# Attention scores in a ring of five PSUM banks, with one accumulator bank and evenly spread projections

### What is the reference?

```python
q, k, v = [(xn @ w.T).reshape(B, S, H, D).transpose(0, 2, 1, 3) for w in (wq, wk, wv)]
q_mag, k_mag = softplus(q), softplus(k)
q_embed = stack([q_mag * cos(qp), q_mag * sin(qp)], -1).reshape(B, H, S, 2 * D)
k_embed = stack([k_mag * cos(kp), k_mag * sin(kp)], -1).reshape(B, H, S, 2 * D)
attn = softmax(einsum('bhsd,bhtd->bhst', q_embed, k_embed) / D ** 0.5)
att_out = einsum('bhst,bhtd->bhsd', attn, v).transpose(0, 2, 1, 3).reshape(B, S, C) @ wo.T
# ffn: three rounds of out = out + coupling * twist(out),
# coupling from gelu(out @ w1), gelu(. @ w2), gelu(. @ w3), sigmoid(. @ w4) and a global net
```

### What was edited?

The scores go to a ring of five 512-wide PSUM banks. A step is now two key blocks by 512 queries; its two matmuls (`sa` and `sb`) take the next two banks of the ring, wait each for its own bank's earlier reader, and `sa` of the next step stands in the order right behind `sb` of this one. Where the two banks are the last and the first of the ring, the exponential is two of 512. `pt` has four buffers. One accumulator bank collects 8 steps; the first V product of a group is put off by one step. Projection matmuls are spread without the burst of four at each group's start, and some VectorE work moves to other steps. (The `clock` bookkeeping in the order decides nothing.)

```diff
+RB = 5
...
+    def step_key(s, n):
+
+        j, i = n // 64, n % 64
+        return (s, j, i // 8 % 2, i // 16, i % 8)
+
     def pv(s, n, turns):
-        j, i = n // 64, n % 64
-        key = (s, j, i // 16 % 2, i // 32, i % 16)
-        if i % 16 == 0:
+        key = step_key(s, n)
+        if key[4] == 0:
             o.add("pvstart", *key[:4], bank="pv0")
-            o.uses["pv1"] = o.uses.get("pv1", 0) + 1
         o.add("pv", *key)
-        if i % 16 == 15:
+        if key[4] == 7:
             o.add("evac", *key[:4])
-            if key[2]:
-                turns.append((s, j, key[3]))
+            if key[2] and key[3] % 2:
+                turns.append((s, key[1], key[3] // 2))
 
     def attention(s, lead, pace):
-
-        turns = []
...
+        o.add("sa", *step_key(s, 0))
...
-                for r, i in enumerate((9, 10, 11, 27)):
+                for r, i in enumerate((11, 11, 19, 27)):
                     side.setdefault(i, []).append(("ktab", s, j + 1, r))
             if 1 <= j < 5:
-                for c, i in enumerate((20, 52)):
+                for c, i in enumerate((36, 52)):
                     side.setdefault(i, []).append(("gcsum", s, 2 * (j - 1) + c))
...
-            mm = [k for k, st in enumerate(fills) if st[0] in ("qk", "v")]
-            total, given, pos, held = len(mm), 0, 0, []
+            total, given, pos, held = sum(st[0] in ("qk", "v") for st in fills), 0, 0, []
             marks = [(-1, 0)] + (pace if j == 0 else []) + [(59, total)]
             for i in range(64):
                 n = j * 64 + i
-                o.add("score", s, j, i // 16 % 2, i // 32, i % 16)
-                ahead = 0
-                while i % 16 == 2 and ahead < 4 and given < total and n > 2:
-                    if fills[pos][0] in ("qk", "v"):
-                        given += 1
-                        ahead += 1
-                    turn_then_put(fills[pos])
-                    pos += 1
+                clock["pe"] = max(clock["pe"], ends[n - 2] + 0.15) + 0.22
+                o.add("sb", *step_key(s, n))
+                clock["act"] = max(clock["act"], clock["pe"] + 0.3) + 0.925
+                ends[n] = clock["act"]
+                if n + 1 < NP * 64:
+                    clock["pe"] += 0.22
+                    o.add("sa", *step_key(s, n + 1))
                 if n >= 2:
-                    pv(s, n - 2, turns)
+                    owed.append(n - 2)
+                    if (n - 2) % 8:
+                        while owed:
+                            pv(s, owed.pop(0), turns)
+                            clock["pe"] += 0.24
...
-                if j == NP - 1 and i % 16 == 6 and turns:
+                if j == NP - 1 and i % 32 == 5 and turns:
                     turn()
-                target = total
+                need = 0
                 for (i0, n0), (i1, n1) in zip(marks, marks[1:]):
                     if i0 < i <= i1:
-                        target = n0 - (n0 - n1) * (i - i0) // (i1 - i0)
-                while given < target or (pos < len(fills) and fills[pos][0] not in ("qk", "v")):
-                    if fills[pos][0] in ("qk", "v"):
+                        need = n0 - (n0 - n1) * (i - i0) // (i1 - i0)
+                if i >= 59:
+                    need = total
+                while pos < len(fills):
+                    st = fills[pos]
+                    if st[0] in ("qk", "v"):
+                        starts = st[-1] == 0
+                        if turns and starts and i % 32 >= 4:
+                            turn()
+                        if given >= need:
+                            break
                         given += 1
-
-                    if fills[pos][0] == "rope" and i % 16 in (14, 15, 0):
-                        held.append(fills[pos])
+                    pos += 1
+                    if st[0] == "rope" and i % 8 in (7, 0):
+                        held.append(st)
                     else:
-                        turn_then_put(fills[pos])
-                    pos += 1
-                while held and i % 16 not in (14, 15, 0):
+                        give(st)
+                while held and i % 8 not in (7, 0):
                     put(held.pop(0))
             for st in held + fills[pos:]:
                 put(st)
-        for n in (NP * 64 - 2, NP * 64 - 1):
+        for n in owed + [NP * 64 - 2, NP * 64 - 1]:
             pv(s, n, turns)
...
-            pace = [(9, 8), (25, 24)]
+            pace = [(7, 8), (28, 24)]
...
-            pace = [(1, 8), (13, 32), (27, 48)]
+            pace = [(1, 8), (7, 32), (28, 48)]
...
-    pt = [R(f"pt{i}", "pt", i * 2 * K, SQC, BF16) for i in range(3)]
+    pt = [R(f"pt{i}", "pt" if i < 3 else "ex", i % 3 * 2 * K, SQC, BF16) for i in range(4)]
...
-    ps_s = [nc.alloc_psum_tensor(f"ps_s{i}", [128, 1024], F32) for i in range(2)]
-    ps_pv = [nc.alloc_psum_tensor(f"ps_pv{i}", [128, 512], F32) for i in range(2)]
+    ring = nc.alloc_psum_tensor("ring", [128, RB * 512], F32)
+    ps_s = [ring[:, 0:1024], ring[:, 1024:2048]]
+    ps_pv = [nc.alloc_psum_tensor("ps_pv", [128, 512], F32)[:], ring[:, 2048:2560]]
     ps_w = [nc.alloc_psum_tensor(f"ps_w{i}", [128, 512], F32) for i in range(2)]
...
+    def halves(n):
+
+        return (2 * n - 2) % RB, (2 * n - 1) % RB
 
...
-            elif kind == "score":
-                s, j, hh, sq, blk = key
-                n = nth("score", *key)
-                if hh == 0 and blk == 0:
-
-                    pe.wait_ge(sem["rope_done"], max(nth("rope", s, j, 1, 1), nth("rope", s, j, 0, sq)))
-                if hh == 0 and sq == 0 and blk == 0:
-                    if j == 0:
-                        for b in range(2):
-                            pe.wait_ge(sem[f"s{b}_free"], s_used[(kind,) + key][b])
-                if n > 2:
-                    pe.wait_ge(sem["exp_done"], n - 2)
-                for m in range(2):
-                    q0 = sq * SQC + m * 512
-                    mm = pe.matmul(ps_s[blk % 2][:, m * 512:(m + 1) * 512], ke[j % 2][hh][:, blk * 128:(blk + 1) * 128],
-                                   qe[j % 2][hh][:, q0:q0 + 512], start=True, stop=True)
-                mm.then_inc(sem["score_full"], 1)
+            elif kind in ("sa", "sb"):
+                s, j, hh, qc, b2 = key
+                n = nth(kind, *key)
+                if kind == "sa" and hh == 0 and b2 == 0:
+                    pe.wait_ge(sem["rope_done"], max(nth("rope", s, j, 1, 0), nth("rope", s, j, 0, qc // 2)))
+                if kind == "sa" and hh == 0 and qc == 0 and b2 == 4:
+                    pe.wait_ge(sem["rope_done"], nth("rope", s, j, 1, 1))
+                if kind == "sa" and n == s * STEPS + 1:
+                    for b, k in ring_used[s]:
+                        pe.wait_ge(sem[f"{b}_free"], k)
+                back = n - 3 if kind == "sa" else n - 2
+                if back > 0:
+                    pe.wait_ge(sem["exp_done"], back)
+                bank, blk = halves(n)[kind == "sb"], 2 * b2 + (kind == "sb")
+                mm = pe.matmul(ring[:, bank * 512:(bank + 1) * 512], ke[j % 2][hh][:, blk * 128:(blk + 1) * 128],
+                               qe[j % 2][hh][:, qc * 512:(qc + 1) * 512], start=True, stop=True)
+                if kind == "sb":
+                    mm.then_inc(sem["score_full"], 1)
             elif kind == "pv":
-                s, j, hh, sq, blk = key
+                s, j, hh, qc, b2 = key
                 n = nth("pv", *key)
                 pe.wait_ge(sem["exp_done"], n)
-                if blk == 0 and hh == 0 and sq == 0 and j == 0:
+                if b2 == 0 and hh == 0 and qc == 0 and j == 0:
                     pe.wait_ge(sem["ones_done"], s + 1)
-                if hh == 0 and sq == 0 and blk % 4 == 0:
-                    b, k = at("v", s, j, blk // 4, 0)
+                if hh == 0 and qc == 0 and b2 % 2 == 0:
+                    b, k = at("v", s, j, b2 // 2, 0)
                     pe.wait_ge(sem[f"{b}_free"], k)
-                _, use = at("pvstart", s, j, hh, sq)
-                at_v = blk * VW + hh * VD
-                for m in range(2):
-                    if blk == 0:
-                        free(f"pv{m}", use if m == 0 else use + pv1_off[s])
-
+                if b2 == 0:
+                    _, use = at("pvstart", s, j, hh, qc)
+                    free("pv0", use)
+                for half in range(2):
+                    blk = 2 * b2 + half
+                    at_v = blk * VW + hh * VD
                     for t in range(4):
-                        mm = pe.matmul(ps_pv[m][:, t * (D + 1):(t + 1) * (D + 1)], pt[(n - 1) % 3][:, (4 * m + t) * 128:(4 * m + t + 1) * 128],
+                        mm = pe.matmul(ps_pv[0][:, t * (D + 1):(t + 1) * (D + 1)], pt[n % 4][:, (4 * half + t) * 128:(4 * half + t + 1) * 128],
                                        V[j % 2][:, at_v:at_v + D + 1], start=(blk == 0 and t == 0), stop=(blk == TB - 1), skip_group_check=True)
-                    if blk == TB - 1 and m == 0:
```

(157 more changed lines are left out.)

### Where does the old version spend its time?

The page is one execution under the profiler, slowest core; times in us unless marked ns, Lnnn a source line. Parts: engine busy times, 40 slices in busy tenths (PEclk is TensorE's granted clock), DMA queues, the critical chain, the costliest instruction groups (busy, mean ns, idle before and its releaser), DMA issues.

```text
span 1931.1 us, 44925 instructions; the slowest of 8 cores (1925.4 to 1931.1 us)
## 1 busy us (share of the span) xinstructions
PE 1719.4 (89%) x16692; PEld 979.4 (51%) x16692; DVE 782.4 (41%) x1410; ACT 1492.9 (77%) x1907; POOL 14.9 (1%) x34
## 2 busy tenths in 40 slices
PE   4799999999998998999758999999999999898995
PEld 3455655655555543444325656556556564343432
DVE  7334345354331034445553344244333212235454
ACT  5689999999999845655538999999999995554643
POOL 0000000000000000000000000000000000000000
PEclk9899999999999999999889999999999999999997
DMA  8201012111007101222430000000100250011212
GB/s 235 32 18 18 18 34 51 40 34 40 13 2 157 31 23 44 81 95 77 132 97 18 18 2 18 18 2 18 18 2 2 57 120 1 1 44 55 77 55 98
DMA packets 21232, 91.68 MB, mean 47 GB/s; under 512 B 2592, under 2 KB 2848, under 8 KB 20000
## 3 DMA queue, kind: packets, MB, share of 16 engines
q1 hardware_dynamic: 17280, 65.07, 10.1%
q0 software_dynamic: 3744, 23.73, 7.4%
HBM read 95.73 MB, written 16.78 MB: 58 GB/s over the span
## 4 chain that ended last, share of the span: by engine, by line
PE 48%; ACT 28%; issue 12%; DVE 10%; DMA 2%; ACTq 1%; DVEq 0%; SPq 0%
ACT pt L756 20%; PE ps_s L541 13%; PE ps_w L637 8%; PE ps_w L622 6%; PE ps_pv L560 6%; PE ps_w L523 6%; PE ps_s L679 3%; PE ps_w L509 3%; ACT mag L745 2%; PE ps_w L649 2%; ACT etmp L735 1%; DVE yt L1078 1%; PE ps_w L588 1%; DVE ua L1067 1%; DVE ub L1067 1%
## 5 line engine op out<-in xcount | busy, mean ns | idle before, releaser
L756 ACT ACTIVATE pt<-ps_s 128x1024 bf16<-128x1024 f32 x1024 | 1009.1, 1025 | 72.0 <-PE ps_s L541 48.0
L541 PE MATMUL ps_s<-qe,ke 128*128 128x512 bf16 x2048 | 611.1, 380 | 78.1 <-ACT pt L756 48.7
L560 PEld LDWEIGHTS ps_pv<-V,pt 128*128 128x128 bf16 x8192 | 384.2, 97 | 253.3 <-issue 17.7
L560 PE MATMUL ps_pv<-V,pt 128*128 128x65 bf16 x8192 | 416.7, 193 | 6.2 <-DVE V L909 2.2
L523 PE MATMUL ps_w<-xn,wqk 128*128 128x512 bf16 x1024 | 308.7, 383 | 15.3 <-ACT etmp L735 10.1
L541 PEld LDWEIGHTS ps_s<-qe,ke 128*128 128x128 bf16 x2048 | 160.7, 98 | 192.6 <-issue 144.1
L795 ACT ACTIVATE h<-ps_w,sm 128x512 bf16<-128x512 f32 x144 | 98.7, 687 | 175.0 <-PE ps_w L637 97.5
L622 PE MATMUL ps_w<-xn,w1t 128*128 128x512 bf16 x768 | 181.7, 379 | 11.7 <-ACT ub L780 8.3
L509 PE MATMUL ps_w<-wqk,xn 128*128 128x128 bf16 x2048 | 163.2, 220 | 0.3 <-issue 0.2
L679 PE MATMUL ps_s<-woT,ai 128*128 128x512 bf16 x512 | 120.3, 387 | 16.4 <-DVE yt L1087 16.4
L921 DVE TENSOR_TENSOR ke<-mag,TcK 64x1024 bf16<-64x1024 bf16 x64 | 43.9, 686 | 201.6 <-ACT mag L745 201.0
(11 more groups left out here) (130 smaller groups left out, 1342.2 us busy)
## 6 DMA issues: line engine op xcount, KB each, us to landing
ut<-x SPq DMA_DIRECT2D x32, 512.0 KB, 4.4
xt<-x SPq DMA_DIRECT2D x32, 512.0 KB, 4.0
out<-yt SPq DMA_DIRECT2D x32, 512.0 KB, 3.3
wqk<-wqk POOLq DMA_DIRECT2D x16, 768.0 KB, 8.7
lx<-x SPq DMA_DIRECT2D x16, 512.0 KB, 7.8
w1t<-cnw POOLq DMA_DIRECT2D x2, 2048.0 KB, 21.5
woT<-wo POOLq DMA_DIRECT2D x2, 2048.0 KB, 43.9
gw<-gcw SPq DMA_DIRECT2D x2, 2048.0 KB, 22.7
```

Source lines behind the costliest of these rows:

```text
L541: mm = pe.matmul(ps_s[blk % 2][:, m * 512:(m + 1) * 512], ke[j % 2][hh][:, blk * 128:(blk + 1) * 128], qe[j % 2][hh][:, q0:q0 + 512], star ...
L560: mm = pe.matmul(ps_pv[m][:, t * (D + 1):(t + 1) * (D + 1)], pt[(n - 1) % 3][:, (4 * m + t) * 128:(4 * m + t + 1) * 128], V[j % 2][:, at_v ...
L756: act.activation(pt[(n - 1) % 3][:], ps_s[blk % 2][:], AF.Exp, bias=-8.0, scale=0.125).then_inc(sem["exp_done"], 1)
```

### What were the times without the change?

| | before |
|---|---|
| profiled execution, its own time | 1932.69 us |
| its span on the slowest core, core 1 | 1931.1 us (cores 1925.4 to 1931.1) |
| busy PE / PEld / DVE / ACT | 1719.4 / 979.4 / 782.4 / 1492.9 us |
| from 260 to 360 us (attention): PE, ACT, DVE busy; granted clock | 93.0, 94.75, 46.5 of 100 us; 1.00 |
| from 1280 to 1380 us (attention): the same | 92.9, 95.2, 37.0 of 100 us; 1.00 |
| from 780 to 880 us (coupling networks): the same | 93.7, 58.3, 48.8 of 100 us; 1.00 |
| exponentials, whole span: count, busy, mean | 1024, 1009.1 us, 1025 ns |
| score matmuls: count | 2048 |

### What was expected?

In the two attention stages neither engine alone was taken to set the pace; ScalarE and TensorE idle by turns. The sum was 1,933 - 55 + 12 = 1,890 us, range 1,840 to 1,940 us, with a chance of 0.72 for faster.

### Did it help?

Run time went down by 2.5%.

The changed kernel takes 1886.5 us (median of 4 runs) against 1933.0 us before: a ratio of 0.975, 95% interval 0.9726 to 0.9774. That is 46.5 us less, where 43 us were forecast (1,890 us).

A forecast was written before the change was run, and what follows sets the result against it.

The forecast's parts named there:

- idle time given back: Attention stages: both engines idle about 0.12 us a step, some 120 us over 1,024 steps; a little under half returns, 55 us.
- the split exponentials: Every fifth attention step wraps round the ring and needs two 512-wide exponentials: 0.06 us more each, 205 times, 12 us.
- This step of the prediction: In attention, a whole pair of score matmuls waits for the buffer of two steps before, so exponentials came 1.00 us apart.
- even projections: In attention, they spare ScalarE the steps in which TensorE brings several at once; part of the 55 us, no own size.
- The fourth buffer: In attention, a fourth probability buffer loosens the exponentials; part of the 55 us, no own size.
- The first half half a step earlier: In attention, the five-bank ring lets a score pair's first half run half a step earlier; part of the 55 us.
- The single accumulator: In attention, emptied twice as often, but a group's first product is put off a step, longer than an eviction: nothing added.
- TensorE as the real limit: Attention: TensorE, 93% busy, limits; ring returns 10 us, splits and accumulator stalls cost 12 + 19 us: 1,954 us; slower 0.20.

### Why the prediction came out near the time, and which of its steps did not hold

The measured change is 1933.0 to 1886.5 us, 46.5 us faster; the forecast was 1,890 us. Its sum was 55 us of idle time given back, less 12 us for the split exponentials.

- **Main cause.** About half of the gain is the fifth score bank, and about half the schedule: no bursts of projections, the first V product of a group put off by a step, and a fourth probability buffer. In the stretch read of attention a step took 1.148 us, while ScalarE's own work for it is about 1.02 us (0.90 us for the exponential and 0.12 us for its share of the projections' activations; the prediction added them up to 1.03). With four banks the changed kernel took 1909.65 us, with five and the same order of work 1883.26 us, on the same chip: 26.4 us. Exponentials in a run start 1.00 us apart with whole pairs in two buffers and 0.94 us apart in the ring, because a pair could start only when the exponential two steps before had ended, and that loop, with TensorE's other matmuls in it, was longer than two of ScalarE's 0.90 us. This step of the prediction held. It read the loss from the idle time of TensorE's weight loads for scores (42.5 us); the row that names it is TensorE's wait for exponentials, 17.3 us in 380 us before and 10.8 us in 360 after.
- **The other half is the schedule, which the prediction had put down to the wrong part.** It said that even projections spare ScalarE the steps in which TensorE brings several at once. Leaving out the bursts alone gave 3.5 us (1931.67 us), since TensorE then stood at the accumulators, 9.7 us in the 360 us read against 1.0 in 380 before, and ScalarE waited behind it. With the first V product put off by a step and the fourth probability buffer as well, the old shape gained 21.3 us (1912.45 us). How the 21.3 us divide among the three, and what the other two gain with the bursts left in, no run shows.
- **The fourth buffer** was named as a helper without a price. With three, the changed kernel took 1896.38 us, 7 to 10 us more but within overlapping intervals, and its exponentials waited for V products, 3.7 us in 328 steps, where the changed kernel shows no such wait. Whether the buffer earns this only because V products are put off wasn't tried apart.
- **The first half half a step earlier** was how the prediction had the ring work. In the changed kernel the first half does run before the exponential of two steps before has ended, in all 329 steps from 200 to 560 us. But with its place in TensorE's order moved back, right before the second half, it does so in only 110 of 328 steps, and the time was 1883.26 us, no worse. So the lead as such is worth nothing that shows; what counts is that its bank is free when TensorE comes to it, and only the second half is left to wait for that exponential.
- **The split exponentials** were put at 0.06 us each, 12 us. Splitting all of them cost 31.4 us for 819, 0.038 us each, which makes about 8 us for the 205. The term was mis-sized by a third: two halves take 2 x 0.48 = 0.96 us, and it set against them 0.90 us, the shortest spacing read, where whole ones in a run are 0.94 us apart. Set against 0.94 us a split costs 0.02 us; the measured 0.038 us lies between.
- **The idle time given back** was put at 55 us, all of it in attention, as a share ("a little under half" of 120 us) and no sum of parts. The two attention stages became 39.9 us shorter, with the splits paid, which makes about 48 us given back; another 7.5 us of the profiled gain lie outside them, in the start-up and between the stages, for which the prediction had no term and which no run takes apart. That the total came within 3.5 us of the forecast is partly luck: 7 us too many here stand against 4 us too many for the splits and 7.5 us left out.
- **The single accumulator**, emptied twice as often, was given no cost, because the put-off step is longer than an eviction. No cost is seen: an eviction is 0.60 us of VectorE's work there (0.18 and 0.42 us), less than a step of 1.10 us, and no wait of TensorE for one is listed from 200 to 560 us.
- **TensorE as the real limit**, the way to the slower side (1,954 us), did not come: its busy share, from 260 to 360 us, rose from 93.0 to 96.1 of 100 us while the step became shorter. The 93% had not been a ceiling.

The Trainium skill, page "Perfetto Trace Analysis", section "Identifying Performance Opportunities", reads a gap that repeats on the engine that should be saturated as a sign that SBUF or PSUM may not hold the next tile. The runs agree that a bank was lacking, as one more took 26.4 us, but the gap itself was small: exponentials recorded with 1.02 us started 1.00 us apart in a run, and ScalarE's idle time before 331 of them was 17.6 us.

The Trainium skill, page "ScalarE: Activation LUTs", section "What ACT_TABLE_LOAD costs", gives an activation with immediate operands 186 ns plus 0.833 ns for each element and an overlap of 93 ns with the next; by that a split would cost 93 ns, an estimate of 19 us for 205. Here the starts of exponentials lie 0.48 us apart for 512 and 0.91 us for 1,024, 0.84 ns for each element more, which agrees, but a split cost 38 ns, and the measurement decides. The exponentials read PSUM; the projections' second activation, which reads SBUF, is 0.52 us from its start to the next one's, where an estimate by those figures gives 0.52 us for 512 elements too.

### What carries over to other kernels?

Where two engines hand tiles back and forth through two buffers, write down the loop: producer, semaphore, consumer, semaphore. If it is longer than two of the consumer's own starts, the consumer can't run at its rate, and the rows may call only a part of it a wait: here ScalarE's waits for scores came to 9.2 us in 380, TensorE's for exponentials to 17.3 us. Handing over smaller pieces, with one spare, can be worth more than the extra instructions that the odd count brings. And an uneven filler in an order of work may be covering a wait: take it out only together with something that covers that wait; here taking it out alone gained 3.5 us, with such cover 21.3 us.

### What did the runs show of the hardware?

The record of an activation can grow while its pace does not. In the kernel with all exponentials split, halves of 512 start 0.48 us apart, and along a stretch without a pause their records grow from 0.59 us (at 299.63 us) to 0.77 us (at 310.27 us); behind a longer distance, 0.60 us, the next is back at 0.66 us. Why it grows no run shows. Exponentials of 1,024 are recorded with about 1.02 us and start 0.90 to 0.92 us apart when nothing holds them. So records of neighbours overlap, and a ScalarE that looked 95% busy at 1.148 us a step had, by its own 1.02 us of work, an estimated 10% to give; the changed kernel got about half of that, 1.091 us, in its stretch. Of a cost, the distance from start to start is to be read.
